# Last layer: the fifth unit's loads wait for the fourth unit's sums, and x is added to three quarters later

**Profiler page.** One profiled execution on the slowest core, in us unless ns is written; L12 is line 12 of the kernel. 1 busy time (PEld: TensorE's weight loads), 2 busy tenths in 40 slices (PEclk: granted clock), 3 DMA queues, 4 the chain that ended last, 5 costly groups with the idle time before them and its releaser, 6 DMA issues.

```text
span 485.5 us, 6518 instructions
## 1 busy us (share of the span) xinstructions
PE 475.8 (98%) x2117; PEld 377.1 (78%) x2117; DVE 348.0 (72%) x495; ACT 246.8 (51%) x389; POOL 85.9 (18%) x155
## 2 busy tenths in 40 slices
PE   6899999999999999999999999999999999999996
PEld 2467767888788888888888888888887888887885
DVE  6998887457768976665767665449978968747784
ACT  3797786776599555531231231116666333335430
POOL 3645520022510220000000000002600200700300
PEclk9999999999999999999999999999999999999999
DMA  8987568999999465555655666747992897999954
GB/s 269 347 286 276 192 209 244 323 333 269 319 301 327 145 202 203 173 190 208 202 179 178 207 211 190 239 126 173 205 264 68 203 255 258 220 244 324 271 98 167
DMA packets 45687, 110.40 MB, mean 227 GB/s; under 512 B 4192, under 2 KB 6240, under 8 KB 45664
## 3 DMA queue, kind: packets, MB, share of 16 engines
q1 hardware_dynamic: 38848, 97.27, 61.2%
q0 software_dynamic: 6528, 12.58, 14.4%
q10 hardware_dynamic: 288, 0.26, 0.2%
HBM read 105.91 MB, written 4.19 MB: 227 GB/s over the span
## 4 chain that ended last, share of the span: by engine, by line
PE 87%; DMA 7%; DVE 3%; issue 1%; ACT 1%; POOL 0%; SPq 0%; DVEq 0%; ACTq 0%
PE bank L1379 60%; PE bank L1476 23%; DMA stage_t<-in_adj_t 4%; PE bank L1337 3%; DMA stage_a<-in_adj_t 2%; DMA wgt<-in_weight 1%; PE bank L1326 1%; PE bank L1350 1%; DVE w_lo L925 0%; ACT w_hi L636 0%; DVE bn L785 0%; DVE x_sb L909 0%; SPq L309 0%; POOL stage_a L492 0%; DVE x_sb L915 0%
## 5 line engine op out<-in xcount | busy, mean ns | idle before, releaser
L1379 PE MATMUL bank<-moving,w_hi 128*128 (+1 forms) x762 | 257.1, 392 | 0.4 <-issue 0.2
L1379 PE MATMUL bank<-moving,w_lo 128*128 (+1 forms) x506 | 197.4, 390 | 0.0
L1379 PEld LDWEIGHTS bank<-moving,w_hi 128*128 128x128 f32 x762 | 143.0, 188 | 33.1 <-issue 1.5
L851 DVE TENSOR_TENSOR w_lo<-stage_t,w_hi 128x640 fp32r<-128x640 f32 (+2 forms) x78 | 78.5, 1006 | 83.0 <-ACT w_hi L585 82.6
L585 ACT ACTIVATE w_hi<-stage_t 128x640 fp32r<-128x640 f32 (+2 forms) x78 | 68.8, 882 | 126.1 <-PE bank L1379 122.0
L1379 PEld LDWEIGHTS bank<-moving,w_lo 128*128 128x128 f32 x506 | 95.0, 188 | 18.7
L1476 PE MATMUL bank<-w_hi,moving 128*128 128x512 f32 x304 | 93.9, 390 | 0.6 <-DVE w_lo L925 0.6
L1476 PEld LDWEIGHTS bank<-w_hi,moving 128*128 128x128 f32 x304 | 56.8, 188 | 13.4 <-DVE w_lo L925 1.9
L1476 PE MATMUL bank<-w_lo,moving 128*128 128x512 f32 x152 | 59.1, 389 | 0.0
L1476 PE MATMUL bank<-third_hi,moving 128*128 128x512 f32 x144 | 44.3, 389 | 0.0
L492 POOL DMA_DIRECT2D stage_a<-in_adj_t x8 | 9.9, 1240 | 180.3 <-DMA stage_a<-in_adj_t 156.5
(11 more groups left out here) (128 smaller groups left out, 456.8 us busy)
## 6 DMA issues: line engine op xcount, KB each, us to landing
stage_t<-in_adj_t SPq DMA_DIRECT2D x38, 512.0 KB, 3.9
stage_a<-in_adj SPq DMA_DIRECT2D x30, 512.0 KB, 4.9
stage_a<-in_adj_t SPq DMA_DIRECT2D x28, 512.0 KB, 8.5
stage_t<-in_adj_t SPq DMA_DIRECT2D x32, 320.0 KB, 5.1
stage_a<-in_adj SPq DMA_DIRECT2D x16, 448.0 KB, 5.8
stage_t<-in_adj_t SPq DMA_DIRECT2D x16, 384.0 KB, 5.6
stage_a<-in_adj SPq DMA_DIRECT2D x16, 384.0 KB, 5.2
stage_t<-in_adj_t POOLq DMA_DIRECT2D x12, 512.0 KB, 12.8
```

What stands on the lines that cost most here:

```text
L851: nc.vector.tensor_tensor(w_lo[:, j % 2, first:cols], from_transpose(c, n, j)[:, first:cols], w_hi[:, j % 2, first:cols].bitcast(F32), ALU ...
L1379: mm = nc.tensor.matmul(bank[:, t % BANKS, :], w[:, i * P:(i + 1) * P], mov, start=(first and m == 0), stop=(last and m == len(passes) - 1))
```

**Starting point.**

| | us |
|---|---|
| median of 3 runs | 485.53 (485.29 to 485.73) |
| profiled execution | 487.27 |
| its span | 485.5 |
| PE busy | 475.8 (98%) |
| DVE busy | 348.0 (72%) |
| ACT busy | 246.8 (51%) |
| POOL busy | 85.9 (18%) |

**Reference program.**

```python
h = maximum(layernorm(x), 0)
x = x + L0(h, adj, ...)          # 4-bit quantised product with a weight, then adj @ support
h = maximum(layernorm(x), 0)
A = (adj + adj.T) * 0.5 + I
dinv = where(A.sum(1) > 0, A.sum(1) ** -0.5, 0)
y = adj @ (dinv[:, None] * A * dinv[None, :]) @ h
return x + y
```

**Modification.** On SyncE, the loads of the fifth unit's pairs wait in addition until the accumulating load of the fourth unit's same pair has landed. The loads of the thirteenth unit and of one x tile move ahead of three stores of the first half chunk, and the stores change order. On GpSimd three of the four adds of x wait until the eleventh unit's loads have landed and the seventh merge is done; the third of them comes after the last unit's accumulating loads.

```diff
             for p in range(PAIRS):
                 sp.wait_ge(block_lo, 2 * PAIRS + p + 1)
+                sp.wait_ge(a1_added[p], 16)
                 load_pair("a2", 1, 1, 0, p)
...
             sp.dma_start(turned_rows(out_t, 1, 1, 0), kept_5[0]).then_inc(stored_first, 16)
-            sp.wait_ge(x_added[1], 16)
-            store_quarter(kept_11[0], 0, 0, 0)
-            sp.wait_ge(x_added[2], 16)
-            store_quarter(kept_3[0], 0, 1, 0)
-            sp.wait_ge(x_added[3], 16)
-            store_quarter(kept_7[0], 1, 0, 0)
-            sp.wait_ge(stored_first, 16)
-            sp.dma_start(x_11, turned_rows(x_t, 0, 0, 1)).then_inc(x_t_loaded[0], 16)
             for p in range(PAIRS):
                 sp.wait_ge(block_lo, 10 * PAIRS + p + 1)
                 sp.wait_ge(block_summed, 2 * PAIRS + p + 1)
                 load_pair("a2", 1, 0, 1, p)
+            sp.wait_ge(stored_first, 16)
+            sp.dma_start(x_11, turned_rows(x_t, 0, 0, 1)).then_inc(x_t_loaded[0], 16)
+            sp.wait_ge(x_added[2], 16)
+            store_quarter(kept_3[0], 0, 1, 0)
+            sp.wait_ge(x_added[1], 16)
+            store_quarter(kept_11[0], 0, 0, 0)
+            sp.wait_ge(x_added[3], 16)
+            store_quarter(kept_7[0], 1, 0, 0)
...
             pool.wait_ge(merged, 4)
             add_x_to(kept_5[0], 1, 1, 0)
-            pool.wait_ge(merged, 5)
+
+            for p in range(PAIRS):
+                pool.wait_ge(a2_loaded[p], 16 * 6)
+            pool.wait_ge(merged, 7)
             add_x_to(kept_3[0], 0, 1, 2)
-            pool.wait_ge(merged, 6)
             add_x_to(kept_11[0], 0, 0, 1)
-            pool.wait_ge(merged, 7)
+            for p in range(PAIRS):
+                to_last_of_sum(1, p)
             add_x_to(kept_7[0], 1, 0, 3)
-            for p in range(PAIRS):
-                to_last_of_sum(1, p)
```

More of the change, by code:

```diff
@@ L527, in _ @@
             add_x_to(kept_5[0], 1, 1, 0)
-            pool.wait_ge(merged, 5)
+            for p in range(PAIRS):
+                pool.wait_ge(a2_loaded[p], 16 * 6)
+            pool.wait_ge(merged, 7)
             add_x_to(kept_3[0], 0, 1, 2)
-            pool.wait_ge(merged, 6)
             add_x_to(kept_11[0], 0, 0, 1)
-            pool.wait_ge(merged, 7)
-            add_x_to(kept_7[0], 1, 0, 3)
             for p in range(PAIRS):
                 to_last_of_sum(1, p)
+            add_x_to(kept_7[0], 1, 0, 3)
         @block.scalar
```

**After the run.** About level: a run takes 0.15% less time than it did.

| | before | after |
|---|---|---|
| median of 21 runs, us | 485.69 (484.92 to 487.43) | 484.80 (484.01 to 486.04) |
| profiled execution / its span, us | 487.27 / 485.5 | 486.04 / 484.3 |
| first to last product of the last layer (starts), us | 328.02 to 481.44: 153.42 | 328.07 to 480.21: 152.14 |

The ratio of after to before is 0.9985, with a 95% interval of 0.9978 to 0.9991: about 0.7 us faster; the medians lie 0.89 us apart. In the two traces the last layer alone became 1.28 us shorter. The time from the start of its last product to the end of the span is the same in both, 4.04 us.

A forecast was written before the change was run, and what follows sets the result against it. The prediction took TensorE to bound the stretch the change touches, with 48 products per unit in about 11 us. Removing one stop gave 485.5 - 0.6 = 484.9 us, with a range of 484.4 to 486.0 us.

The forecast's parts named there:

- its list of waits: TensorE's profiled waits before the change; for the last layer's products it holds one stop, 0.6 us, for a VectorE low part.
- one stop of 0.6 us: Fourth unit's last pair: sum lands at 367.24, product starts at 369.61 after 0.60 us idle; the change was expected to remove it.
- the fifth unit's loads delay the fourth unit's sums: The new wait takes up to 2 MB off the transfers while those sums form; under 1 us earlier removes the stop.
- the second half of the change: Later adds of x and SyncE's freeing from the wait ended at 443.30: claimed to remove no wait of TensorE.
- strongest rival: Late adds delay the last unit's sums beyond about 9 us left, or hold final stores: 487 us; slower overall 0.18.

**Why the time was forecast rightly, and for a wrong reason.**

The main cause of the gain is the later adds of x, not the new wait of the fifth unit's loads. With the adds at their old place the accumulating loads filled the transfer engines while the eleventh unit's operands were loaded, so these landed after about 11 us, came late to ScalarE, and TensorE lost 0.34 to 0.70 us. The loss was in every one of the five traces with the early adds and in none of the three with the late ones. With the later adds and SyncE's new order alone the kernel took 485.35 us, a ratio of 0.9987 to the kernel before (0.9974 to 1.0000); with SyncE's new order alone 486.04 us, 0.9998; with the fifth unit's wait alone 486.10 us, 1.0006; with the whole change, run beside these, 485.27 us, 0.9984.

The share of the two queues between 426 and 431 us shows the contention. Before (queue, packets, MB, time of its packets as a share of the 16 engines; the shares add up to over 100%):

```profile
q0 software_dynamic: 437, 0.85, 92.0%
q1 hardware_dynamic: 158, 0.32, 19.2%
```

After:

```profile
q1 hardware_dynamic: 659, 1.29, 70.5%
q0 software_dynamic: 183, 0.34, 37.1%
```

q0 holds GpSimd's accumulating loads, q1 SyncE's plain ones. Before, SyncE's loads moved 0.32 MB in these 5 us, after 1.29 MB. The Trainium skill says in "DMA: Bandwidth & Descriptors", under "Issuing engines are not separate DMA queues", that transfers which SyncE, ScalarE and GpSimd start end up on the same 16 engines and interleave. The traces agree: the same four loads, issued at the same place in the stream of products, took 11.2 us in the median beside all four adds of x, and 5.7 us with three of the adds moved.

Point by point:

- The prediction took TensorE as what bounds the stretch, and its list of waits as complete, with one stop of 0.6 us. The first half holds: each us that a product starts later shows in the last layer's length. The second half misread the list. A matmul's end is modelled, about 0.39 us after its start, while the next one starts after about 0.23 us. So an idle time begins to count only when a start is 0.16 us late, and the delays of 0.11 to 0.14 us near 443 and 446 us were in no row of the matmuls. The row of weight loads had them: 1.9 us in four waits for VectorE's low parts, against 0.2 us in one wait after. The stop listed at 0.6 us cost 0.87 us by the starts. The Trainium skill's "Perfetto Trace Analysis" says of the Tensor Engine instruction that the profiler estimates the end time; the start times carried this reading.
- It said that the fifth unit's loads delay the fourth unit's sums, and that a wait removes the stop and with it 0.6 us. The mechanism is real. With the sums made to go out about 2 us later, the last one landed after 19.7 us without the wait and 17.4 us with it, and a loss of 1.02 us on TensorE at this place fell to nothing (486.76 and 485.38 us). But the kernel before need not issue them so late. In its own profile a load of the third unit came late and moved the sums back; in the two other traces without the wait, of kernels that differ from it only after 417 us, the stop did not occur. The step that failed is taking a stop of one profiled execution, which took 487.27 us where the median is 485.69, as a cost of every run. In its place the later adds gave the gain. How often the stop occurs is not known; the wait alone gave no gain that the timing shows.
- It said that the second half of the change, the later adds of x and SyncE's new order, removes no wait of TensorE. This is the step that was wrong in kind. It removes the loss of 0.34 to 0.70 us in the eleventh unit, and it brought the measured gain. Four waits of ScalarE of 1 to 3 us for the same unit's loads stood in the timeline before; they were the sign to look for.
- Its strongest rival was that the late adds delay the last unit's sums or the final stores, for 487 us. They did not: the sums took 12.0 us to landing, 13.5 before, the product stream stayed whole to its end, and the time from its last start to the end of the span is 4.04 us in both. The thirteenth unit's loads no longer wait behind stores either, but the order alone gave 0.9998, no difference.

The predicted 484.9 us and the measured 484.8 us thus agree by luck: the 0.6 us that was counted for a stop which is not in every run is about the size of the loss that was not foreseen.

**What to carry to other kernels.**

When TensorE is full, look for lost time in its start times and weight loads, and in operand-making engines that begin to wait for transfers; a list of matmul waits left out delays under 0.16 us here. Before a stop in one profile is priced, compare that execution's time with the median and look at what released it: a stop set by the landing of a transfer may not be there in the next run. An accumulating load that no product waits for delayed the loads beside it here (11.2 us against 5.7), so move such a load into a stretch where no operand is near its deadline.

**What the runs showed of the hardware.**

With accumulating loads alone the transfer engines moved less. Between 418 and 424 us before, with only GpSimd's queue at work, all 16 engines were counted as busy (a share of 112.7%) at 205 GB/s:

```profile
DMA packets 639, 1.23 MB, mean 205 GB/s; under 512 B 39, under 2 KB 39, under 8 KB 639
## 3 DMA queue, kind: packets, MB, share of 16 engines
q0 software_dynamic: 639, 1.23, 112.7%
```

Between 426 and 431 us after, where most of the bytes were plain loads, the same engines moved 325 GB/s:

```profile
DMA packets 842, 1.63 MB, mean 325 GB/s; under 512 B 48, under 2 KB 48, under 8 KB 842
```

The shares of the two queues between 426 and 431 us, shown further up, give the price: the accumulating packets took 108 to 109% of the engines' 5 us per MB (92.0% for 0.85 MB before, 37.1% for 0.34 MB after), the plain ones 55 to 60% (19.2% for 0.32 MB before, 70.5% for 1.29 MB after). So in these traces a MB added in flight took nearly twice the engine time of a MB loaded, and the plain loads beside it paid. Whether the adding costs this or GpSimd's queue is not separated: every accumulating load of this kernel goes through that queue, and no plain one does.
